# A block-transformer kernel on one core: attention stages in a new order, softmax maxima and row sums taken in pairs

### Which function is being tuned?

```python
def _flash_tiled(q, k, v, scale):            # L2_attn: 16 heads of 64, key blocks of 64
    ...
    def step(carry, kv):
        o, m, l = carry
        kj, vj = kv
        s = jnp.einsum('bhnqd,bhkd->bhnqk', qb, kj) * scale
        m_new = jnp.maximum(m, s.max(axis=-1))
        p = jnp.exp(s - m_new[..., None])
        alpha = jnp.exp(m - m_new)
        l_new = alpha * l + p.sum(axis=-1)
        o_new = (alpha[..., None] * o + jnp.einsum('bhnqk,bhkd->bhnqd', p, vj)) / l_new[..., None]
        return ((o_new, m_new, l_new), None)
...
x = x + _layernorm(_L0_ffn_ref(_layernorm(x, axis=-1), L0_ffn_wqkv, ...), axis=-1)   # two layers of windowed attention and FFN
...
x = x + _layernorm(_L2_attn_ref(_layernorm(x, axis=-1), L2_attn_Wq, ...), axis=-1)   # the tiled softmax
```

### Which lines change?

In both stages every engine gets a new order of its steps. In the windowed attention a step of the loop now holds three batches: the projection and norms of one (x0), rotation, scores, softmax and first values of the one ahead of it (x1), and the remaining values and output projection of the one ahead of that (x2). In the tiled softmax the step is a pair of units (the same heads, both query halves); the block maxima of a pair are one instruction over four PSUM banks, its row sums are one, and the small steps on maxima and factors are one for the pair; the transposes and values of a pair come two or three steps behind its scores; the copy of the batch's input goes from VectorE to ScalarE; the first batch's projections use four banks, and the last projection is cut in two halves that ride with the values.

```diff
-        S = p.sb("probs", [P, 2, HG, T])
+        S = p.sb("probs", [P, 2, 2, HG, T])
...
-        OT = p.sb("heads_out_featmajor", [P, CB, T])
-        bm, m, al, ls, rs, f = (p.sb(n, [P, 2, 16]) for n in ("bm", "m", "alpha", "l", "rowsum", "f"))
+        OT = p.sb("heads_out_featmajor", [P, 2, CB, T])
+        bm, m, al, ls, rs, f = (p.sb(n, [P, 2, 32]) for n in ("bm", "m", "alpha", "l", "rowsum", "f"))
...
+        def of_pair(op, b, slot, before, j, stage, *rest):
+
+            if j >= stage:
+                if b is not None:
+                    op(b, slot, j - stage, *rest)
+            elif before is not None:
+                op(before, 1 - slot, j - stage + NP, *rest)
...
+                def fill(behind, slot, n):
+                    if behind is not None:
+                        pe.wait_ge(projected, behind * 12 + n)
+                        project(behind, 1 - slot, n, n, k.bank[7])
+
+                def score(b, slot, j, u):
+                    if j == 0 and not (isinstance(b, int) and b == 0):
                         pe.wait_ge(projected, b * 12 + 8)
+                    if not (isinstance(b, int) and b == 0 and j == 0):
+                        pe.wait_ge(shifted, (b * NP + j - 1) * 2 + u + 1)
                     for h in range(HG):
...
+                def last_projection(slot, parts):
+                    for n in parts:
+                        t, c = n // CB, n % CB
+                        mm = nc.tensor.matmul(k.bank[6][:, 256 + t * D:256 + (t + 1) * D], OT[:, slot, c, t * P:(t + 1) * P],
+                                              wo[:, c, :], start=c == 0, stop=c == CB - 1)
+                    return mm
...
+                    if u == 1 and j % 2 == 0 and not (isinstance(b, int) and b == 0):
+                        mm = last_projection(1 - slot, range(4 * j, 4 * j + 8))
+                    mm.then_inc(heads, 1)
...
+                def step(b, slot, behind, before, j):
+                    fill(behind, slot, 3 * j)
+                    of_pair(turn, b, slot, before, j, 3, 1)
+                    if not (isinstance(b, int) and b == 0 and j == 0):
+                        of_pair(score, b, slot, before, j, 0, 0)
+                    of_pair(values, b, slot, before, j, 3, 0)
+                    fill(behind, slot, 3 * j + 1)
+                    if not (isinstance(b, int) and b == 0 and j == 0):
+                        of_pair(score, b, slot, before, j, 0, 1)
+                    of_pair(turn, b, slot, before, j, 2, 0)
+                    fill(behind, slot, 3 * j + 2)
+                    of_pair(values, b, slot, before, j, 3, 1)
...
+                    for j in range(NP):
+                        step(b, slot, behind, before, j)
+
+                for i, n in enumerate(FIRST):
+                    if i >= 4:
+                        pe.wait_ge(projected, i - 3)
+                    project(0, 0, n, i, k.bank[4 + i % 4])
+                    if i == 3:
+                        pe.wait_ge(projected, 2)
+                        score(0, 0, 0, 0)
+                        score(0, 0, 0, 1)
+                pe.wait_ge(projected, 12)
                 batches(pe, batch)
+                for j in range(3):
+                    step(None, 0, None, B - 1, j)
+                pe.wait_ge(heads_out, B * NP * 2)
+                last_projection(1, range(2 * CB)).then_inc(final, 1)
...
+                def load_x(b, slot):
+                    nc.scalar.activation(xb[:, slot], k.HT[:, bass.ds(b, 1), PAD:PAD + T].rearrange("p a t -> p (a t)"),
+                                         ACT.Copy).then_inc(xb_ready, 1)
+
+                def decays(b, slot, j):
+                    act.wait_ge(shifted, (b * NP + j) * 2 + 1)
+                    nc.scalar.activation(later(al, j % 2), later(al, j % 2), ACT.Exp, scale=DK ** -0.5).then_inc(alphas, 1)
+
+                def exps(b, slot, j, u):
+                    act.wait_ge(shifted, (b * NP + j) * 2 + u + 1)
+                    nc.scalar.activation(S[:, j % 2, u], S[:, j % 2, u], ACT.Exp, scale=DK ** -0.5).then_inc(exped, 1)
...
+                def step(b, slot, behind, before, j):
+                    drained(behind, slot, 3 * j)
+                    of_pair(evacuate, b, slot, before, j, 3, 1, 0)
+                    of_pair(exps, b, slot, before, j, 1, 1)
+                    of_pair(evacuate, b, slot, before, j, 3, 1, 1)
+                    of_pair(out, b, slot, before, j, 3, 0)
+                    drained(behind, slot, 3 * j + 1)
+                    of_pair(evacuate, b, slot, before, j, 2, 0, 0)
+                    of_pair(decays, b, slot, before, j, 1)
+                    of_pair(evacuate, b, slot, before, j, 2, 0, 1)
+                    drained(behind, slot, 3 * j + 2)
+                    of_pair(exps, b, slot, before, j, 0, 0)
+                    of_pair(out, b, slot, before, j, 3, 1)
...
             @block.vector
             def _(dve):
                 vv = nc.vector
+
+                def maxima(b, slot, j):
+                    dve.wait_ge(scores, (b * NP + j) * 2 + 2)
+                    vv.tensor_reduce(bm[:, j % 2, :], k.banks[:, 0:4, :].rearrange("p b (a t) -> p (b a) t", t=T // NJ), AXX, ALU.max)
+
+                def running_max(b, slot, j):
+                    s = j % 2
                     dve.drain()
                     vv.tensor_tensor_scan(m[:, s, :], forget[:], bm[:, s, :], 0.0, ALU.add, ALU.max)
                     dve.drain()
                     vv.tensor_tensor(later(al, s), sooner(m, s), later(m, s), ALU.subtract)
+
+                def shift(b, slot, j, u):
+                    n = (b * NP + j) * 2 + u
+                    if not (isinstance(b, int) and n < 4):
+                        dve.wait_ge(weighted, n - 3)
+                    vv.tensor_tensor(blocks(S[:, j % 2, u]), scores_of(u), over(m[:, j % 2, 16 * u:16 * u + 16], T // NJ),
+                                     ALU.subtract).then_inc(shifted, 1)
+
+                def row_sums(b, slot, j):
+                    dve.wait_ge(exped, (b * NP + j) * 2 + 2)
+                    vv.tensor_reduce(rs[:, j % 2, :], S[:, j % 2].rearrange("p u h (j t) -> p (u h j) t", j=NJ), AXX, ALU.add)
...
-                def load_x(b):
-                    vv.tensor_copy(xb[:], k.HT[:, bass.ds(b, 1), PAD:PAD + T].rearrange("p a t -> p (a t)")).then_inc(xb_ready, 1)
+                def step(b, slot, behind, before, j):
+                    of_pair(shift, b, slot, before, j, 1, 1)
+                    of_pair(maxima, b, slot, before, j, 0)
+                    of_pair(row_sums, b, slot, before, j, 1)
+                    of_pair(running_max, b, slot, before, j, 0)
+                    of_pair(shift, b, slot, before, j, 0, 0)
+                    of_pair(factors, b, slot, before, j, 1)
...
-        TB = (4, 0)
+        TB = 4
         O = p.sb("heads_out", [P, TPB, 512])
...
+        def batches(eng, step):
+
+            step(0, None, None)
+            step(1, 0, None)
+            with eng.Fori(2, B) as b:
+                step(b, b - 1, b - 2)
+            step(None, B - 1, B - 2)
+            step(None, None, B - 1)
+
+        def after(eng, name, n):
+            if not (isinstance(n, int) and n <= 0):
+                eng.wait_ge(q[name], n)
...
+                def project(b, t):
+                    if t == 0:
+                        pe.wait_ge(q["xb_ready"], b + 1)
+                        after(pe, "pt_act", (b - 1) * NU * 2)
+                        after(pe, "pt_dve", (b - 1) * NU)
+                    else:
+                        pe.wait_ge(q["read_out"], b * TPB + 1)
+                    for n in range(3):
+                        i = nc.tensor.matmul(k.bank[4 + n][:], xb[:, t * P:(t + 1) * P], wqkv[:, n * 512:(n + 1) * 512],
+                                             start=True, stop=True)
+                    i.then_inc(q["proj"], 1)
+
+                def turn_qk(b):
+                    pe.wait_ge(q["rotated"], b + 1)
+                    after(pe, "s_read", b * NU)
+                    for n in range(4):
+                        for c in range(CB):
+                            i = nc.tensor.transpose(k.bank[n][:, c * P:(c + 1) * P],
+                                                    qk[:, n % 2, n // 2].rearrange("p h d -> p (h d)")[:, c * P:(c + 1) * P],
+                                                    k.ident[:])
+                        i.then_inc(q["turned"], 1)
+
...
-                def turn(b, u):
+                def turn_probs(x0, b, u):
                     pe.wait_ge(q["exped"], b * NU + u + 1)
+                    if u == 0 and x0 is not None:
+                        pe.wait_ge(q["read_out"], x0 * TPB + 2)
+                    else:
+                        after(pe, "pt_act", (b * NU + u) * 2)
+                        after(pe, "pt_dve", b * NU + u)
                     for n in range(HG * 3):
-                        i = nc.tensor.transpose(k.bank[TB[u] + n // 4][:, n % 4 * P:(n % 4 + 1) * P],
```

(127 more changed lines are left out.)

346 lines of the change are left out of this document (112 added, 234 removed).

### What did one profiled run look like?

How to read it: one execution, slowest core, us unless ns; L and a number is a source line. 1 busy time by engine, 2 the same in 40 slices (tenths; PEclk the granted TensorE clock), 3 DMA queues, 4 the chain that set the end, 5 groups by cost and what they waited for, 6 DMA issues and landing times. The chain is left out here.

```text
span 5362.6 us, 75658 instructions
## 1 busy us (share of the span) xinstructions
PE 4220.5 (79%) x19773; PEld 2678.0 (50%) x19773; DVE 3846.1 (72%) x6816; ACT 2401.0 (45%) x4956; POOL 2812.2 (52%) x2705
## 2 busy tenths in 40 slices
PE   5999999999577667658778875588888867888884
PEld 4777777777466456547335553233333323333332
DVE  5766766666465356456227776699999969999995
ACT  3545545454133233223224443266666625666661
POOL 2555555555333143133002223089999908999991
PEclk8989988888677767678879997699999978999997
DMA  1000000000000000000000000000000000000000
GB/s 47 8 8 8 8 8 8 9 7 8 14 0 0 19 0 0 7 4 0 22 16 1 1 1 14 8 0 0 0 0 0 0 7 0 0 0 0 0 0 12
DMA packets 89933, 33.17 MB, mean 6 GB/s; under 512 B 77888, under 2 KB 85968, under 8 KB 88784
## 3 DMA queue, kind: packets, MB, share of 16 engines
q1 hardware_dynamic: 89680, 30.15, 2.4%
HBM read 24.86 MB, written 5.24 MB: 6 GB/s over the span
## 5 line engine op out<-in xcount | busy, mean ns | idle before, releaser
L2878 POOL TENSOR_TENSOR dBx<-dtx,b_row 128x1024 f32<-128x1024 f32 x512 | 1219.8, 2383 | 3.9 <-ACT b_row L2844 3.9
L2912 DVE TENSOR_TENSOR_SCAN h<-banks,dBx 128x1024 f32<-128x1024 f32 x512 | 1168.5, 2283 | 18.5 <-ACT banks L2838 18.5
L2796 PE MATMUL banks<-hc,ident 128*128 128x512 f32 x2048 | 964.4, 593 | 0.0
L2838 ACT ACTIVATE banks<-dt,A 128x510 f32<-128x510 f32 x1024 | 661.6, 682 | 3.6 <-DVE h L2912 3.6
L2844 ACT ACTIVATE b_row<-banks 128x512 f32<-128x512 f32 x512 | 305.9, 598 | 574.2 <-PE banks L2780 574.2
L2796 PEld LDWEIGHTS banks<-hc,ident 128*128 128x128 f32 x2048 | 388.6, 190 | 272.5 <-issue 247.1
L2920 DVE TENSOR_TENSOR hc<-h,banks 128x768 f32<-128x768 f32 x512 | 478.5, 935 | 9.9 <-ACT c_row L2849 6.6
L2887 POOL TENSOR_TENSOR hc<-h,c_row 128x256 f32<-128x256 f32 x512 | 376.7, 736 | 55.1 <-ACT c_row L2849 28.7
L2780 PE MATMUL banks<-bc_lo,selectors 128*128 128x512 bf16 x1024 | 391.3, 382 | 0.0
L2779 PE MATMUL banks<-bc_hm_c,selectors 128*128 128x512 bf16 x512 | 197.3, 385 | 186.8 <-DVE hc L2920 186.8
L801 POOL TENSOR_TENSOR weighted<-probs,f 128x1024 f32<-128x1024 f32 x64 | 121.8, 1903 | 359.0 <-DVE f L844 359.0
(11 more groups left out here) (411 smaller groups left out, 9319.3 us busy)
## 6 DMA issues: line engine op xcount, KB each, us to landing
delta_blocks<-A_turned SPq DMA_DIRECT2D x256, 8.0 KB, 1.5
inv_turned<-delta_blocks SPq DMA_DIRECT2D x256, 8.0 KB, 1.7
blocks<-delta_blocks SPq DMA_DIRECT2D x32, 64.0 KB, 2.1
delta_blocks<-blocks_inv SPq DMA_DIRECT2D x32, 64.0 KB, 1.9
wh<-in_l1f_wh SPq DMA_DIRECT2D x1, 2048.0 KB, 8.3
wqkv<-in_l0f_wqkv SPq DMA_DIRECT2D x2, 768.0 KB, 4.1
residual<-in_x SPq DMA_DIRECT2D x1, 1024.0 KB, 4.7
wv<-in_l0a_wv SPq DMA_DIRECT2D x1, 1024.0 KB, 7.2
```

Source lines behind the costliest of these rows:

```text
L2796: i = nc.tensor.matmul(k.bank[e], k.ident[:], hc[:, s, e, :], start=False, stop=False)
L2838: i = nc.scalar.activation(a3[:, :, 1:], d3[:, :, 1:], ACT.Exp, scale=mem["A"][:, e, bass.ds(n, 1)])
L2878: nc.gpsimd.tensor_tensor(dBx[:, s % NS], dtx[:, :, bass.ds(c * SCH, SCH)], across(bsb[:, s % NS, :], SE), ALU.mult).then_inc(q["dbx_ready ...
L2912: v.tensor_tensor_scan(flat(h[:, s % NS]), flat(k.banks[:, at:at + SE, :]), flat(dBx[:, s]), 0.0, ALU.mult, ALU.add).then_inc(q["scanned"], 1)
```

### How fast was the old version?

| what | value |
|---|---|
| median of 3 runs | 5345.99 us (5333.31 to 5357.66) |
| the profiled execution, its own time | 5364.76 us |
| span of the profile | 5362.6 us |
| TensorE matmul busy | 4220.5 us (79%) |
| VectorE busy | 3846.1 us (72%) |
| ScalarE busy | 2401.0 us (45%) |
| GpSimd busy | 2812.2 us (52%) |
| windowed attention, first to last qkv read-out | 1448.4 to 2151.1 us |
| tiled softmax, first to last projection read-out | 2771.6 to 3193.3 us |

### What happened to the run time?

The edit saved 4.1% of the run time.

The changed kernel takes 5128.3 us (5113.5 to 5143.7), the kernel before 5347.6 us (5333.3 to 5357.7): 219 us less, ratio 0.9592 with a 95% interval of 0.9552 to 0.9633. The profiled executions took 5118.3 us and 5364.8 us, spans 5116.3 and 5362.6 us, so the pair of profiles is 246 us apart.

What follows compares the result with a forecast made beforehand. It took a batch's own chain to bound the windowed layers and TensorE, at 11.3 us a pair, to become the softmax's limit: 5346 - 145 - 54 = 5147 us, predicted as 5150, range 5085 to 5220 us.

Steps and rivals of the forecast that it cites:

- No engine limits a windowed layer: Windowed attention: a batch's own chain, 41.5 us between read-outs, sets the time; spreading it over three steps overlaps three batches.
- 11 us saved on each of 16 batches: Windowed attention: 30 us a batch expected; 176 us saved, less about 16 a layer for fill and drain: 145 us.
- TensorE's 31 us fall if the clock rises: Windowed attention: TensorE needs 31 us a batch at clock 0.70, less if it nears the softmax stage's 0.93.
- 2048 elements cost 2.26 us: Tiled softmax: a 2048-element reduction costs 2.26 us, and VectorE falls from 11.0 to about 9 us a pair.
- TensorE's 11.3 us a pair is the limit: Tiled softmax: TensorE becomes the limit; with a wait left, 12.3 us a pair for 14.0, 54 us over 32 pairs.
- merging instructions of VectorE, 2.1 us a pair: Tiled softmax: maxima fall from 2.74 to 2.26 us a pair, row sums 2.42 to 2.26, small steps by some 1.5.
- the 1.5 forecast: Tiled softmax: VectorE's small steps, run once a pair and not twice, save some 1.5 us a pair.
- nothing but a wait: Tiled softmax: a wait is left because the maxima need both units' scores, the second starting only after the shift just ahead.
- Four banks at the start pay for the deeper drain: Tiled softmax: the first projections, in four banks, make up for the deeper drain, so neither enters the sum.

### Why the forecast of a faster kernel was right, and where its steps were off

The main cause is not the same in the two stages. A windowed layer ran as one batch's chain through all engines, and the new order puts other batches into its waits: 38.9 us a batch became 31.6. The tiled softmax goes at the pace of VectorE's own loop, and the change gave VectorE less to do: its busy time in the stage fell from 370.3 to 289.4 us, of which merging the instructions of two units brought 46. The 219 us split into 123 us from the windowed attention (with it alone changed the kernel took 5224.7 us against 5347.6) and 96 us from the tiled softmax (5224.7 to 5128.3).

- *No engine limits a windowed layer; a batch's own chain does, and three batches in a step take it apart.* Right. ScalarE's 13 us of waiting for the turned heads fell to 1.0 us, and the mean step from 38.9 to 31.6 us. With the tail of a batch run by itself again, the step was 48.1 us and the kernel 256 us slower. That run also made the next batch's normalising wait, so it shows that the overlap is what carries the gain, and not how much of it is the tail alone.
- *11 us saved on each of 16 batches, from 41.5 to 30 us, less 16 us a layer for the longer fill and drain, 145 us in all.* Both terms were off. The new steps, 31.6 and 31.0 us in the mean, are near the 30. But 41.5 was the longest step of the first layer and not the usual one: the means before were 38.9 and 38.7 us, so a batch saves 7.2 and 7.7 us, 58 and 62 us a layer. The two layers gained 60.7 and 67.9 us in the profiles, 129 in all, so nothing is left for a longer fill and drain: the first two distances between read-outs add up to 62.0 us where they were 70.1, and from the last read-out to the end of the layer it is 62.8 us where it was 71.6.
- *TensorE's 31 us fall if the clock rises.* Right, as a side gain: the granted clock of the first layer rose from 0.69 to 0.77 and TensorE's busy time fell from 242.8 to 221.6 us for the same work. 2.4 GHz is full speed and 1.2 GHz the other level, so these are mixtures. How much of the 61 us is due to the clock can't be told from these runs; it went back to 0.70 as soon as the overlap was taken away.
- *In the softmax, 2048 elements cost 2.26 us and VectorE falls from 11.0 to about 9 us a pair.* Right: 2.29 and 2.28 us, and 9.04 us a pair (289.4 us over 32 pairs). By the same count it had been 11.6 (370.3 us).
- *Then TensorE's 11.3 us a pair is the limit, so 12.3 us and 54 us saved.* Wrong, and this is the step that failed. The pair takes 11.00 us, down from 13.67, and the stage gained 96 us. TensorE's busy time isn't a floor: in a steady stretch it was 267.1 us over 27.3 pairs, 9.8 us a pair, at a clock of 0.98 and not 0.93 (the mean transpose took 280 ns, not 305). By an estimate from the clocks alone, 11.3 x 0.93 / 0.98 would be 10.7; the rest goes with the denser stream: at the same 0.98 it was 10.3 us a pair with VectorE's instructions made for each unit again and 10.0 in the same stretch of the changed kernel. That matmuls overlap more when they stand close would explain it; no run shows it by itself. What sets the pair is VectorE's own loop, 9 us of work and the 2 us in which TensorE makes the second unit's scores. Splitting the reductions again, with every order kept, cost 0.44 us a pair; letting the first unit's maxima run before the second's scores took 0.97 us off, to 10.03 us, and the kernel to 5098.5 us. Neither fits TensorE as the limit at 11.0 us. In that last kernel it was busy 9.7 us a pair, 96% of the stretch, at full speed: there it comes near to being one.
- *The softmax gains from merging instructions of VectorE, 2.1 us a pair.* Half of it. With maxima, row sums, running maxima and factors all made for each unit again, in the new order, a pair took 12.34 us: merging is worth 1.34 us, some 43 us of the 96. The small steps gave 0.90 us, not the 1.5 forecast; the reductions 0.44, not 0.64.
- *Everything else in the softmax was put at nothing but a wait.* The other 53 us were missed: 1.33 us a pair and a shorter start. Of them 34.7 us are less busy time of VectorE: 15.0 us in the scans of the running maxima, which no longer meet GpSimd's weighting (below), 8.8 us in the input's copy, given to ScalarE (6.4 us of it lengthening beside the weighting), 3.9 us in the shift in one piece. The stage's first wait for scores was 21.7 us shorter; the others didn't shrink (46.3 us, then 52.9). So although TensorE's wait for GpSimd's weighting ahead of its transposes fell from 89.4 to 0.2 us, no run shows what that is worth by itself. It is needed for the merging: with transposes and values of the merged pairs one step earlier, TensorE stood for the weighting 10 us a step, a pair took 21.4 us and the kernel 5442 us.
- *Four banks at the start pay for the deeper drain.* More than that: start and drain together gained 14 us.

Too much in the windowed layers and too little in the softmax partly cancelled: 145 + 54 us forecast against 129 + 96 in the profiles (123 + 96 in the timed runs). That the total, 199 us against 219, came out far nearer than the softmax stage, 54 against 96, is luck.

### What carries over to other kernels?

In a loop over engines with fixed orders, ask of each engine what stands in its order behind a wait. An instruction that waits long (the transposes, for a weighting by another engine) belongs a step or more behind the work that others are waiting for, and merging instructions over a pair makes that lag a must: pairs without it ran at 21.4 us, units without it at 13.7, units with it at 12.3 (other edits are in that difference too), pairs with it at 11.0.

Busy time read in a stretch with gaps and a lowered clock is not a floor for TensorE: the same softmax work took 11.3 us a pair at 0.93, 9.8 at 0.98 and 9.7 at 1.00 in denser streams. Nor is one step a stage: take a mean over the stage before multiplying. Look for the closed loop, and price a merged instruction both ways, by what it saves and by what it must now wait for: the maxima over four banks saved one fixed cost and brought 1 us of wait.

### What did the runs show of the hardware?

Instructions of VectorE whose two inputs both lie in SBUF took longer when GpSimd was at work. VectorE's eight rotary products of the windowed attention took 2.76 us together in most steps of the changed kernel, where GpSimd's multiplications had just ended, and 7.49 us in nearly every step of the kernel with two batches in a step, where they were running. There single ones took 410 to 2106 ns:

```profile
1592.14 6.06 POOL L1498 TENSOR_TENSOR qk_rotated<-qk_normed,table 128x512 f32<-128x512 f32 x4 [18.40 <-DVE qk_normed L1529]
1598.16 2.07 POOL L1490 TENSOR_TENSOR squares<-qkv_ahead 128x1024 f32<-128x1024 f32 x1
```
```profile
L1538 DVE TENSOR_TENSOR qk_turned_part<-qk_normed,table x8: 410/864/2106, 1594.4 to 1601.4; 128x256 f32<-128x256 f32 x8
```

GpSimd was busy through about 6 of VectorE's 7.5 us, and it was VectorE that paid: GpSimd's four took 6.06 us, for 5.73 us in the changed kernel. The changed kernel shows all grades of it: 7.49 us for its first batch, where GpSimd ran through most of the products, and 4.32 us in the step where it ran for the first 2.0 us of them. The Trainium skill, SBUF — State Buffer, SBUF: two separate sides, tells of a port pair shared by VectorE and GpSimd that is held for a whole instruction, by VectorE when it has two SBUF inputs; the products have two, and single waits of up to 1.7 us, about one GpSimd instruction of 1.5 us, agree with it. No run here took the overlap away by itself.

The scans of the running maxima in the tiled softmax, which read two tiles in SBUF as well, tell the same. In the kernel before, 38 of the 64 started while GpSimd's weighting ran, took 0.27 to 0.76 us and ended 0.04 to 0.06 us behind its end; the other 26 took 0.19 us:

```profile
2950.26 1.90 POOL L801 TENSOR_TENSOR weighted<-probs,f 128x1024 f32<-128x1024 f32 x1 [4.26 <-DVE f L844]
...
2951.75 0.45 DVE L820 TENSOR_TENSOR_SCAN m<-forget,bm 128x16 f32<-128x16 f32 x1
...
2959.48 0.19 DVE L820 TENSOR_TENSOR_SCAN m<-forget,bm 128x16 f32<-128x16 f32 x1
```

With the new order and the same scans for each unit none met the weighting, and all 64 took 0.19 us: 15.0 us less, without an instruction less. The copies of the batch's input show it too, though they have one input: in the kernel before, the five that started while the weighting ran took 1.43 to 1.92 us, the other three 0.28 to 0.30. So about 21 us of the busy time that VectorE lost in the softmax stage had been lengthening beside GpSimd and not work.

The untouched first block differed by 32 us between profiles of kernels that share it (1382.1 to 1413.8 us), as much as one experiment here was to show: stage by stage the profiles compare more finely than the totals do.
